# A layer's linear attention, placed inside a neighbour pass of the graph kernel

## The chip, the cores and the metric

The kernel runs on one core of one Trainium2 chip. A core has TensorE (PE; its weight loads are listed as PEld), VectorE (DVE), ScalarE (ACT), GpSimd (POOL) and SyncE (SP). Each runs its own instruction list in order, and they meet through semaphores. The metric is the device time of one execution in microseconds.

## The reference, cut to what matters

A graph transformer with two layers on 3125 nodes of 256 features and 53125 edges. Layer 0 is SAGE, a kernel attention and 16 experts; layer 1 adds a GATv2 of two passes and a linear attention to the layer-normed input, and then 8 experts. Of layer 1, the parts at hand are:

```python
xl, xr = x @ Wl0, x @ Wr0                                   # GATv2, first pass, 2 heads of 64
logit = sum(leaky_relu(xl[src] + xr[dst]) * att0)           # softmax over each node's edges
out = segment_sum(softmax(logit) * xl[src], dst)
q, k, v = split(rmsnorm(x) @ w_qkv)                         # linear attention, 4 heads of 32
k, v = concat(mem_k, k), concat(mem_v, v)
q, k = softmax(q over features) * 32 ** -0.5, softmax(k over nodes)
mixed = rmsnorm((q @ (k.T @ v)) @ w_out + b_out)
x = x + normed + mixed + gat
```

## The kernel before

Nodes lie 128 to a tile, in T = 25 tiles; all data is float32. `build` calls the stages one after the other, each in blocks that end in a barrier over all engines.

`layer1_project` projects the normed rows `g.xn` through the helper `project` (25 steps of a tile: VectorE copies the row, TensorE transposes two halves, ScalarE copies them back, TensorE multiplies, VectorE and ScalarE take the columns, GpSimd stores a table row by an indirect DMA, line 617). Of the 644 output columns 260 belong to the GAT and 384 to q, k and v, scaled by `rn` on the way out (lines 1598 to 1600).

`attention1` follows. A first block takes the maximum of the keys and of each query head, the exponentials, sums 25 tiles of k and v into a context on TensorE (lines 1694 and 1695), masks it by head and folds it into the output weights `wp`. Then `project` runs 25 steps for the output (lines 1708 to 1710: bias, square, sum), and a last block scales by the root of the sums and adds to `g.x` (lines 1723 to 1729, each over all 6400 columns).

`gat` is the neighbour pass, called for table_l and later for table_g. After a small set-up block, its main block goes over lists of neighbours in turns of Q = 8 steps; a step handles four neighbours of 128 nodes. GpSimd issues four indirect gathers (line 1802) into one of eight row slots, free once ScalarE has weighted what lay there eight steps earlier. VectorE takes the maximum with the node's own row (line 1830), the logits (1819), the running maximum and, five steps late, merges the sum (1860). ScalarE takes the exponential two steps late (1870) and weights the rows three steps late (1878); TensorE sums them (1892). SyncE loads the index lists by halves (line 741). `whole_lists` runs turn 0 as straight code and the others as a loop; here there are 15 turns, 120 steps.

## Time and profile before

| | us |
|---|---|
| median of 3 runs (5018.06 to 5025.51) | 5024.88 |
| the profiled execution | 5023.99 |
| its span | 5022.3 |
| TensorE busy | 2760.0 |
| GpSimd busy | 2482.7 |
| VectorE busy | 2169.1 |
| ScalarE busy | 1064.8 |

The span is the time from the first to the last instruction, and the profiled execution's own time lies 1.7 us above it. Busy times are sums over stages of different kinds. Register, branch and semaphore instructions are not counted as busy; "issue" is idle time for which the profile shows no other engine or DMA.

### The profile page before, as it was taken

What the parts mean: (1) busy time and instruction counts of PE and PEld (TensorE: products, weight loads), DVE (VectorE), ACT (ScalarE), POOL (GpSimd) and SP (SyncE); (2) the same over time, 40 slices, a digit from 0 to 9 for tenths busy, and PEclk for the clock granted to TensorE, in tenths of its full rate; (3) what the DMA queues carried; (4) which work ended last, traced back from release to release, by engine and by line L of the source; (5) the groups of instructions that cost most, each with busy time, mean ns of one, the idle gap of its engine ahead of it and who ended that gap; (6) DMA issues with size and microseconds to landing.
All of it is one profiled execution on the core that took longest, in us unless ns stands there. A gap on an engine that the chain in (4) does not pass through costs nothing. (4 is left out here: it accounts for less than half of the span.)

```text
span 5022.3 us, 61019 instructions
## 1 busy us (share of the span) xinstructions
PE 2760.0 (55%) x12556; PEld 2345.5 (47%) x12556; DVE 2169.1 (43%) x8420; ACT 1064.8 (21%) x3818; POOL 2482.7 (49%) x2591
## 2 busy tenths in 40 slices
PE   0028577734899994436991643444434555532781
PEld 0014577733799994325981522333323333321681
DVE  3224545443444443531114464555546666662002
ACT  0001011101222221001110203444423444420230
POOL 2321577774666667022003207777627777724115
PEclk9569555557555555557995855555566777765895
DMA  3010333332322333003452002222304333311542
GB/s 133 7 52 20 75 99 101 100 101 54 83 80 80 82 82 95 12 27 128 145 170 87 17 1 53 56 55 55 50 32 98 98 97 97 97 34 51 142 124 85
DMA packets 221345, 383.60 MB, mean 76 GB/s; under 512 B 79702, under 2 KB 133601, under 8 KB 221151
## 3 DMA queue, kind: packets, MB, share of 16 engines
q0 software_dynamic: 110864, 288.14, 22.2%
q1 hardware_dynamic: 83886, 68.58, 4.7%
q10 hardware_dynamic: 26400, 25.17, 1.5%
q14 instruction: 180, 1.47, 0.1%
q8 instruction: 15, 0.25, 0.0%
HBM read 327.56 MB, written 54.13 MB: 76 GB/s over the span
## 5 line engine op out<-in xcount | busy, mean ns | idle before, releaser
L810 POOL DMA_INDIRECT sage_rows<-table_y,sage_idx x960 | 977.7, 1018 | 427.5 <-issue 283.6
L1892 PE MATMUL g_ps<-g_scaled,ident 128*128 128x132 f32 (+1 forms) x1920 | 624.4, 499 | 796.2 <-ACT g_scaled L1878 796.2
L1892 PEld LDWEIGHTS g_ps<-g_scaled,ident 128*128 128x128 f32 x1920 | 468.3, 302 | 952.9 <-ACT g_scaled L1878 517.8
L1802 POOL DMA_INDIRECT g_rows<-table_l,g_idx x480 | 466.5, 972 | 309.3 <-DMA g_idx<-slots 163.6
L1802 POOL DMA_INDIRECT g_rows<-table_g,g_idx x480 | 524.5, 1093 | 184.2 <-issue 144.7
L1878 ACT ACTIVATE g_scaled<-g_rows,g_weight 128x66 f32<-128x66 f32 (+1 forms) x1920 | 535.4, 361 | 0.3 <-PE g_ps L1892 0.2
L919 PE MATMUL kf_m<-v,kf_feat 128*128 (+2 forms) x2000 | 403.9, 382 | 120.9 <-DVE kf_feat L882 120.9
L919 PEld LDWEIGHTS kf_m<-v,kf_feat 128*128 128x128 f32 (+1 forms) x2000 | 392.3, 311 | 133.8 <-issue 127.3
L993 PEld LDWEIGHTS qf_y<-mix,qf_featT 128*128 128x128 f32 (+1 forms) x2000 | 448.2, 333 | 0.0
L993 PE MATMUL qf_y<-mix,qf_featT 128*128 128x33 f32 (+1 forms) x2000 | 435.2, 390 | 0.0
L1830 DVE TENSOR_TENSOR g_mix<-g_rows,xr 128x536 f32<-128x536 f32 (+1 forms) x240 | 236.3, 984 | 375.2 <-issue 134.2
L1819 DVE CUSTOM_DVE_ANT_0 g_junk<-g_mix,g_att 128x67 f32<-128x67 f32 (+1 forms) x1920 | 388.6, 257 | 1.0 <-issue 0.2
L1350 PE MATMUL e_ps_h<-e_xT,e_wi 128*128 128x128 f32 x2720 | 342.6, 285 | 51.4 <-DMA e_bias_in<-in_L_ffn_b_dram 28.9
L1350 PEld LDWEIGHTS e_ps_h<-e_xT,e_wi 128*128 128x128 f32 x2720 | 332.4, 200 | 72.6 <-DMA e_bias_in<-in_L_ffn_b_dram 31.2
L827 DVE TENSOR_TENSOR sage_rows<-sage_rows 128x512 f32<-128x512 f32 x240 | 166.0, 692 | 424.5 <-DMA sage_rows<-table_y,sage_idx 408.5
L1328 POOL DMA_DIRECT2D e_xin<-sorted_x x112 | 60.4, 539 | 534.0 <-PE e_ps_t L1339 513.4
L575 PE MATMUL p_ps<-p_wt,p_rowT 128*128 128x256 f32 (+3 forms) x900 | 287.4, 470 | 49.5 <-ACT p_rowT L594 49.5
L985 PE MATMUL qf_t<-ident,qf_feat 128*128 128x128 f32 (+1 forms) x1000 | 261.4, 427 | 45.6 <-DVE qf_feat L882 44.5
L882 DVE TENSOR_TENSOR qf_feat<-qf_vals 128x544 f32<-128x544 f32 x200 | 144.4, 722 | 323.0 <-ACT qf_vals L871 267.0
L985 PEld LDWEIGHTS qf_t<-ident,qf_feat 128*128 128x128 f32 (+1 forms) x1000 | 219.0, 252 | 55.3 <-DVE qf_feat L882 34.9
L575 PEld LDWEIGHTS p_ps<-p_wt,p_rowT 128*128 128x128 f32 x900 | 173.2, 211 | 137.4 <-ACT p_rowT L594 80.4
L1870 ACT ACTIVATE g_weight<-g_logits 128x10 f32<-128x10 f32 x240 | 50.6, 211 | 796.4 <-DVE g_logits L1851 796.4
(451 smaller groups left out, 3545.4 us busy)
## 6 DMA issues: line engine op xcount, KB each, us to landing
...
sage_rows<-table_y,sage_idx POOLq DMA_INDIRECT x960, 2.8
...
```

What stands on the lines that cost most here:

```text
L575: last = nc.tensor.matmul(bank(slot)(m)[:, 0:w], rowT[:, slot, b * P:(b + 1) * P], weight[:, b, col:col + w], start=(b == 0), stop=(b == k ...
L810: nc.gpsimd.indirect_dma_start(rows_[:, q % SAGE_RING, u, :], None, table, bass.IndirectOffsetOnAxis(ap=idx[:, q // 4, k:k + 1], axis=0)). ...
L827: v.tensor_tensor(a[:, 0:2, :], a[:, 0:2, :], a[:, 2:4, :], ALU.add).then_inc(paired, 1)
L919: last = nc.tensor.matmul(m[0:w, col:col + HD + 1], feat[:, h % SLOTS, f:f + w], tile(g.v1, i)[:, h * (HD + 1):(h + 1) * (HD + 1)], start= ...
L985: last = nc.tensor.transpose(out, feat[:, h % SLOTS, f:f + w], c.ident[:])
L993: last = nc.tensor.matmul(ps_y[side][:, h * (HD + 1):(h + 1) * (HD + 1)], featT[0:w, h % 2, b * P:(b + 1) * P], g.mix[0:w, h * NB + b, :], ...
L1350: last = nc.tensor.matmul(o, wi[m][:, k, b, hb * P:(hb + 1) * P], xT[:, k, b * P:(b + 1) * P], start=(b == 0), stop=(b == 1))
L1802: nc.gpsimd.indirect_dma_start(rows_[:, q, u, :], None, table, bass.IndirectOffsetOnAxis(ap=idx[:, q // 4, k:k + 1], axis=0)).then_inc(gat ...
L1819: last = v.tensor_tensor_reduce(junk[:, k % 2, u * GAT_HEADS + h, :], mix[:, k % 4, u, a], att[:, a], 1.0, 0.0, ALU.mult, ALU.add, logits[ ...
L1830: v.tensor_tensor(mix[:, q % 4, :, :], rows_[:, q, :, :], nxr[:, bass.ds(t, 1), :].to_broadcast([P, GROUP, F]), ALU.max).then_inc(mixed, 1)
L1878: last = nc.scalar.activation(scaled[:, k % 2, u, h * (C + 2):(h + 1) * (C + 2)], rows_[:, k, u, h * (C + 3):h * (C + 3) + C + 2], ACT.Cop ...
L1892: last = nc.tensor.matmul(ps[k % BANKS][:, 0:W], c.ident[:], scaled[:, k % 2, u, :], start=(u == 0), stop=(u == GROUP - 1))
```

## The change

The columns of q, k and v leave `layer1_project`; their weights stay in `g.w_mix`. `attention1` goes, and a class `Attention1` holds the same operations as single steps for each engine. The first call of `gat` gets it as `mixer`, the second does not. SyncE issues the attention's five loads ahead of the index lists. VectorE, ScalarE and TensorE now run turns 0 to 11 as straight code (`beside_lists`) and the rest as a loop; in each step, after the pass's own part, comes a part of the attention. Turns 0 to 4 take the projection of q, k and v, a tile per step in five of eight steps, spread over four steps (transpose, copy, multiply, take); turn 5 takes the keys and the context, in which the addition of `xn` to `x` is cut in five; turns 6 to 10 the output projection, written over `xn`; turn 11 the norm, cut in five. GpSimd and SyncE keep their loops. Waits are counted by semaphores, and a part's wait stands in the engine's list where the part stands. Shortened:

```diff
-    W = 2 * L + 3 * C1
+    W = 2 * L
...
-                sp.dma_start(wt[:, :, 2 * L:2 * L + C1], k_out(g.w_qkv1[:, 2 * C1:3 * C1])).then_inc(loaded, 16)
-                sp.dma_start(wt[:, :, 2 * L + C1:W], k_out(g.w_qkv1[:, 0:2 * C1])).then_inc(loaded, 16)
+                sp.dma_start(wm[:, :, 0:C1], k_out(g.w_qkv1[:, 2 * C1:3 * C1])).then_inc(loaded, 16)
+                sp.dma_start(wm[:, :, C1:3 * C1], k_out(g.w_qkv1[:, 0:2 * C1])).then_inc(loaded, 16)
...
-            near(v, tile(g.xr, k), bank(1)[:, 0:L], CH)
-            v.tensor_scalar(tile(g.vv, k), bank(1)[:, L:L + C1], tile_col(rn, k), None, ALU.mult)
-            v.tensor_scalar(tile(g.kk, k), bank(2)[:, C1:2 * C1], tile_col(rn, k), None, ALU.mult)
-            return v.tensor_scalar(tile(g.qq, k), bank(2)[:, 0:C1], tile_col(rn, k), None, ALU.mult)
+            return near(v, tile(g.xr, k), bank(1)[:, 0:L], CH)
...
-        project(nc, s, c, "p2", 2, wt, [(0, L), (L, L + C1), (2 * L + C1, 2 * C1)], fill, take_dve, take_act, 0,
+        project(nc, s, c, "p2", 2, wt, [(0, L), (L, L)], fill, take_dve, take_act, 0,
...
-def attention1(nc, s, c, g):
-
...
+class Attention1:
...
+    def load(self, sp):
+
+        g, loaded = self.g, self.loaded
+        sp.dma_start(self.mk[:], g.mem_kv[0].rearrange("h d m -> (h d) m")).then_inc(loaded, 16)
...
+    def earlier(self, eng, sem, t0, p):
+
+        need = t0 + p - (0 if p == 0 else 1)
+        if not (isinstance(need, int) and need <= 0):
+            eng.wait_ge(sem, need)
+
+    def pe(self, pe, phase, t0, q):
+
+        nc, c, g = self.nc, self.c, self.g
+        if phase in ("qkv", "out"):
+            width, turned, copied, product, taken = ((2, self.turned, self.copied, self.product, self.taken) if phase == "qkv" else
+                                                     (1, self.turned2, self.copied2, self.product2, self.taken2))
+            if 2 <= q < UN + 2:
+                p = q - 2
+                pe.wait_ge(copied, t0 + p + 1)
+                self.earlier(pe, taken, t0, p)
+                out = self.ps[p % 2]
+                for b in range(width):
+                    rhs = g.w_mix[:, b, :] if phase == "qkv" else self.wp[:]
+                    last = nc.tensor.matmul(out[:, 0:3 * C1 if phase == "qkv" else D], self.rowT[:, p % 2, b * P:(b + 1) * P], rhs,
+                                            start=(b == 0), stop=(b == width - 1))
+                last.then_inc(product, 1)
+            if q < UN:
+                self.earlier(pe, copied, t0, q)
+                source = (g.xn if phase == "qkv" else g.qq)[:, t0 + q, :]
+                for b in range(width):
+                    last = nc.tensor.transpose(self.ps_t[q % 2][:, b * P:(b + 1) * P], source[:, b * P:(b + 1) * P], c.ident[:])
+                last.then_inc(turned, 1)
+        if phase == "keys":
+            ps = self.ps
+            if q == 1:
+                pe.wait_ge(self.loaded, 80)
+                pe.wait_ge(self.key_max, 1)
...
+            if q == 6:
+                pe.wait_ge(self.k_exp, 2)
+                for t in range(T):
+                    nc.tensor.matmul(ps[0][:, 0:P], g.vv[:, t, :], g.kk[:, t, :], start=(t == 0), stop=False)
+                    nc.tensor.matmul(ps[1][:, 0:1], g.kk[:, t, :], c.ones[:, 0:1], start=(t == 0), stop=False)
+                nc.tensor.matmul(ps[0][:, 0:P], self.mvT[:], self.mkT[:], start=False, stop=True)
+                nc.tensor.matmul(ps[1][:, 0:1], self.mkT[:], c.ones[0:MEM, 0:1], start=False, stop=True).then_inc(self.context, 1)
...
+    def act(self, ac, phase, t0, q):
+
+        nc, g = self.nc, self.g
+        if phase in ("qkv", "out") and 1 <= q < UN + 1:
+            p = q - 1
+            width, turned, copied, product = ((2, self.turned, self.copied, self.product) if phase == "qkv" else
+                                              (1, self.turned2, self.copied2, self.product2))
+            ac.wait_ge(turned, t0 + p + 1)
+            self.earlier(ac, product, t0, p)
+            nc.scalar.copy(self.rowT[:, p % 2, 0:width * P], self.ps_t[p % 2][:, 0:width * P]).then_inc(copied, 1)
+        if phase == "keys":
+            if q == 1:
...
+        if phase == "norm" and q == 0:
+            ac.wait_ge(self.taken2, T)
+            nc.scalar.activation(self.ss[:], self.ss[:], ACT.Sqrt).then_inc(self.rooted, 1)
+
+    def vector(self, ve, phase, t0, q):
+
+        nc, c, g = self.nc, self.c, self.g
+        v = nc.vector
+        if phase == "qkv" and 3 <= q < UN + 3:
+            p, k = q - 3, t0 + q - 3
+            got = self.ps[p % 2]
+            ve.wait_ge(self.product, k + 1)
+            v.tensor_scalar(tile(g.vv, k), got[:, 0:C1], tile_col(g.rn, k), None, ALU.mult)
+            v.tensor_scalar(tile(g.kk, k), got[:, 2 * C1:3 * C1], tile_col(g.rn, k), None, ALU.mult)
+            v.tensor_scalar(tile(g.qq, k), got[:, C1:2 * C1], tile_col(g.rn, k), None, ALU.mult).then_inc(self.taken, 1)
+        if phase == "out" and 3 <= q < UN + 3:
+            p, k = q - 3, t0 + q - 3
+            ve.wait_ge(self.product2, k + 1)
+            v.tensor_tensor(tile(g.xn, k), self.ps[p % 2][:, 0:D], self.bias[:], ALU.add).then_inc(self.added, 1)
+            ve.wait_ge(self.added, k + 1)
+            v.tensor_tensor(self.sq[:], tile(g.xn, k), tile(g.xn, k), ALU.mult).then_inc(self.squared, 1)
+            ve.wait_ge(self.squared, k + 1)
+            settle(ve, c)
+            v.tensor_reduce(tile_col(self.ss, k), self.sq[:], AX, ALU.add).then_inc(self.taken2, 1)
+        if phase == "keys":
+            self.keys(ve, q)
+        if phase == "norm":
+            lk = self.lk_end = self.lk_end or link(ve, self.dve_end)
+            if q == 1:
+                ve.wait_ge(self.rooted, 1)
+                lk(v.tensor_scalar(self.ss[:], self.ss[:], NORM_EPS, None, ALU.max))
+                lk(v.reciprocal(self.ss[:], self.ss[:]))
+            if 1 <= q < UN + 1:
+                a = slice((q - 1) * UN, q * UN)
+                o = g.xn[:, a, :]
+                lk(v.tensor_tensor(o, o, bcast(self.ss[:, a], D), ALU.mult))
+                lk(v.tensor_tensor(o, o, self.gout[:].unsqueeze(1).to_broadcast([P, UN, D]), ALU.mult))
+                lk(v.tensor_tensor(g.x[:, a, :], g.x[:, a, :], o, ALU.add))
+
+    def keys(self, ve, q):
+
+        nc, c, g = self.nc, self.c, self.g
+        v, ps = nc.vector, self.ps
+        lk = self.lk = self.lk or link(ve, self.dve)
+        heads = g.qq[:].rearrange("p t (h d) -> p (t h) d", d=H1)
+        if q < UN:
+            a = slice(q * UN, (q + 1) * UN)
+            v.tensor_tensor(g.x[:, a, :], g.x[:, a, :], g.xn[:, a, :], ALU.add)
+        if q == 0:
...
+        if q == 2:
+            ve.wait_ge(self.loaded, 80)
+            lk(v.tensor_reduce(self.top[:, 0:1], self.mk[:], AX, ALU.max))
+            ve.wait_ge(self.flipped, 1)
...
+        if q == 7:
+            ve.wait_ge(self.context, 1)
+            v.tensor_tensor(self.ctx_m[:], ps[0][:, 0:P], c.head[:].rearrange("p h d -> p (h d)"), ALU.mult).then_inc(self.masked, 1)
+            lk(v.reciprocal(self.z[:], ps[1][:, 0:1]))
+            lk(v.tensor_scalar(self.z[:], self.z[:], float(H1) ** -0.5, None, ALU.mult))
+            ve.wait_ge(self.mixed, 1)
+            lk(v.tensor_scalar(self.wp[:], self.ps_t[0][:, 0:D], self.z[:, 0:1], None, ALU.mult))
+def beside_lists(eng, c, step):
+
+    n = eng.value_load(c.loops[0:1, 0:1], min_val=FLOOR - 1, max_val=MAX_ITERS)
+    each = T // UN
+    for i in range(2 * each + 2):
+        phase, t0 = ("qkv", i * UN) if i < each else ("keys", 0) if i == each else ("out", (i - each - 1) * UN) if i <= 2 * each else ("norm", 0)
+        for q in range(Q):
+            step(i, q, lambda lag: i * Q + q >= lag, phase, t0)
+    with eng.Fori(2 * each + 1, n) as j:
+        for q in range(Q):
+            step(j + 1, q, lambda lag: True, None, 0)
+    return n + 1
+
+
+def gat(nc, s, c, name, g, table, C, acc, nxr, att_w, mixer=None):
...
 
-        def lists(eng, step, drain):
-            n = whole_lists(eng, c, step)
+        def lists(eng, step, drain, more=None):
+
+            def both(i, q, on, phase, t0):
+                step(i, q, on)
+                if phase:
+                    more(eng, phase, t0, q)
+
+            n = beside_lists(eng, c, both) if mixer else whole_lists(eng, c, step)
             for q in range(drain):
                 step(n, q, lambda lag: lag > q)
 
         @block.sync
         def _(sp):
+            if mixer:
+                mixer.load(sp)
             half_lists(sp, c, g, idx, tno, got, listed, mixed)
 
...
+            lists(ve, step, MRG, mixer and mixer.vector)
+            lists(ac, step, WGT, mixer and mixer.act)
+            lists(pe, step, SUM, mixer and mixer.pe)
...
+                g.rn, g.w_mix = sb("rn", [P, T]), sb("w_mix", [P, 2, 3 * C1])
                 layer1_project(nc, s, c, g)
-                attention1(nc, s, c, g)
-            s.close()
-            gat(nc, s, c, "g1", g, g.table_l, C1 // GAT_HEADS, g.att, g.xr, g.att_w0)
+                s.close()
+                gat(nc, s, c, "g1", g, g.table_l, C1 // GAT_HEADS, g.att, g.xr, g.att_w0, Attention1(nc, s, c, g, w))
```

## Rows read from the trace of the kernel before

**Rows 1.** The page: span, and the gathers of the first pass.

```profile
span 5022.3 us, 61019 instructions
...
L1802 POOL DMA_INDIRECT g_rows<-table_l,g_idx x480 | 466.5, 972 | 309.3 <-DMA g_idx<-slots 163.6
```

**Rows 2.** Stretches, us: length, busy PE, PEld, DVE, ACT, POOL; granted clock, DMA share.

```profile
2757.00:2857.10 100.10, 71.71 (x350) 56.19 (x350) 35.79 (x157) 18.33 (x75) 30.81 (x57) 0.93 0.05 17
2857.10:2993.50 136.40, 64.57 (x186) 40.97 (x186) 90.69 (x127) 15.38 (x31) 0.00 (x0) 0.50 0.01 3
3014.00:3649.60 635.60, 253.75 (x960) 217.46 (x960) 337.65 (x2640) 258.12 (x1081) 466.46 (x480) 0.50 0.27 53
```

**Rows 3.** Timeline (start us, duration us, engine, line, operation): ends of the stages.

```profile
2857.11 0.34 SPq L1631 DMA_DIRECT2D la_mk<-in_L_mix_mem_kv_dram  x1
...
2993.51 0.33 SPq L1752 DMA_DIRECT2D g_att<-in_L_gnn_att_dram  x1
...
3016.43 1.00 POOL L1802 DMA_INDIRECT g_rows<-table_l,g_idx  x1 [163.32 <-DMA g_idx<-slots]
...
3022.92 0.72 DVE L1830 TENSOR_TENSOR g_mix<-g_rows,xr 128x536 f32<-128x536 f32 x1 [9.89 <-DMA g_rows<-table_l,g_idx]
...
3627.50 1.34 POOL L1802 DMA_INDIRECT g_rows<-table_l,g_idx  x1 [0.30 <-issue]
```

**Rows 4.** Timeline: VectorE behind a loop head, with GpSimd and TensorE.

```profile
3309.70 0.72 DVE L1830 TENSOR_TENSOR g_mix<-g_rows,xr 128x536 f32<-128x536 f32 x1 [3.81 <-issue]
...
3314.04 0.94 POOL L1802 DMA_INDIRECT g_rows<-table_l,g_idx  x1 [0.30 <-issue]
...
3315.16 0.72 DVE L1830 TENSOR_TENSOR g_mix<-g_rows,xr 128x536 f32<-128x536 f32 x1 [0.50 <-issue]
3315.29 1.41 POOL L1802 DMA_INDIRECT g_rows<-table_l,g_idx  x1 [0.30 <-issue]
...
3319.24 0.72 DVE L1830 TENSOR_TENSOR g_mix<-g_rows,xr 128x536 f32<-128x536 f32 x1 [0.50 <-issue]
...
3319.88 2.12 PE L1892 MATMUL g_ps<-g_scaled,ident 128*128 128x132 f32 x8 [1.89 <-ACT g_scaled L1878]
```

**Rows 5.** Timeline: the attention's chain on VectorE, and TensorE's first context product.

```profile
2857.16 0.15 DVE L1643 TENSOR_SCALAR la_pen<-valid 128x1 f32<-128x1 f32 x1 [5.47 <-PEq L530]
...
2870.07 0.15 DVE L1652 TENSOR_REDUCE la_top<-la_mk 128x1 f32<-128x4 f32 x1
...
2876.31 3.48 DVE L1663 TENSOR_REDUCE la_qm<-qq 128x100 f32<-128x3200 f32 x1
...
2879.55 0.80 PE L1694 MATMUL la_ps<-kk,vv 128*128 128x128 f32 x2 [7.64 <-ACT la_mkT L1681]
...
2880.63 3.49 DVE L1665 TENSOR_TENSOR qq<-qq,la_qm 128x3200 f32<-128x3200 f32 x1
...
2902.08 0.29 DVE L1668 TENSOR_TENSOR la_ctx_m<-la_ps,head 128x128 f32<-128x128 f32 x1 [17.96 <-PE la_ps L1697]
...
2903.76 0.48 DVE L1673 TENSOR_SCALAR la_wp<-la_ps,la_z 128x256 f32<-128x256 f32 x1 [0.80 <-PE la_ps L1699]
```

**Rows 6.** Timeline: one step of the output projection, first operation of the norm.

```profile
2907.88 0.42 DVE L1708 TENSOR_TENSOR la_o<-p_ps,la_bias 128x256 f32 x1 [2.17 <-PE p_ps L575]
...
2908.90 0.42 DVE L1710 TENSOR_REDUCE la_ss<-la_sq 128x256 f32 x1
...
2964.54 6.83 DVE L1723 TENSOR_TENSOR x<-x,xn 128x6400 f32<-128x6400 f32 x1 [0.32 <-PEq L530]
```

**Rows 7.** Line 617, the projections' stores: durations (ns), first and last start.

```profile
L617 POOL DMA_INDIRECT table_l<-p_yout,p_where x25: 978/980/1079, 2767.8 to 2852.1; - x25
L617 POOL DMA_INDIRECT table_g<-p_yout,p_where x25: 981/983/1064, 3664.6 to 3726.7; - x25
```

**Rows 8.** Timeline: one step of the projection before the pass.

```profile
2769.18 0.34 DVE L1598 TENSOR_SCALAR vv<-p_ps,p_rn 128x128 f32 x1
...
2769.37 2.45 PE L575 MATMUL p_ps<-p_wt,p_rowT 128*128 128x130 f32 x12 [0.46 <-ACT p_rowT L594]
```

More of the change, by code:

```diff
@@ L1581, in _ @@
                 for b in range(2):
-                    v.tensor_scalar(wt[:, b, 2 * L:W], wt[:, b, 2 * L:W], gp[:, b:b + 1], float(D) ** 0.5, ALU.mult, ALU.mult)
+                    v.tensor_scalar(wm[:, b, :], wm[:, b, :], gp[:, b:b + 1], float(D) ** 0.5, ALU.mult, ALU.mult)
                 ve.wait_ge(act, 1)
@@ new lines, in __init__ @@
+        self.rowT, self.sq = sb("rowT", [P, 2, D]), sb("sq", [P, D])
+        self.ps_t = [x.enter_context(nc.psum_tensor(f"la_ps_t{n}", [P, 512], F32)) for n in range(2)]
+        self.ps = [x.enter_context(nc.psum_tensor(f"la_ps{n}", [P, 512], F32)) for n in range(2)]
+        self.loaded = s("la_loaded")
+        self.turned, self.copied, self.product, self.taken = (s("la_qkv_" + n) for n in ("turned", "copied", "product", "taken"))
+        self.turned2, self.copied2, self.product2, self.taken2, self.added, self.squared = (
+            s("la_out_" + n) for n in ("turned", "copied", "product", "taken", "added", "squared"))
@@ new lines, in __init__ @@
+        self.dve, self.dve_end, self.flipped, self.spread, self.context, self.mixed = (
+            s("la_" + n) for n in ("dve", "dve_end", "flipped", "spread", "context", "mixed"))
+        self.key_max, self.q_ready, self.q_exp, self.scaled, self.k_ready, self.k_exp, self.masked, self.rooted = (
+            s("la_" + n) for n in ("key_max", "q_ready", "q_exp", "scaled", "k_ready", "k_exp", "masked", "rooted"))
+        self.lk, self.lk_end = None, None
+    def load(self, sp):
+        g, loaded = self.g, self.loaded
+        sp.dma_start(self.mk[:], g.mem_kv[0].rearrange("h d m -> (h d) m")).then_inc(loaded, 16)
+        sp.dma_start(self.mv[:], g.mem_kv[1].rearrange("h d m -> (h d) m")).then_inc(loaded, 16)
+        sp.dma_start(self.wout[:], g.w_out1).then_inc(loaded, 16)
+        sp.dma_start(self.bias[:], g.b_out1[None, :].to_broadcast([P, D])).then_inc(loaded, 16)
+        sp.dma_start(self.gout[:], g.g_out1[None, :].to_broadcast([P, D])).then_inc(loaded, 16)
@@ new lines, in earlier @@
+    def earlier(self, eng, sem, t0, p):
[28 more added lines that the diff above has]
+                pe.wait_ge(self.key_max, 1)
+                nc.tensor.transpose(ps[0][:, 0:P], self.km[:], c.ident[:])
+                nc.tensor.transpose(ps[0][0:MEM, P:2 * P], self.mk[:], c.ident[:])
+                nc.tensor.transpose(ps[0][0:MEM, 2 * P:3 * P], self.mv[:], c.ident[:]).then_inc(self.flipped, 1)
+            if q == 3:
+                pe.wait_ge(self.scaled, 1)
+                nc.tensor.matmul(ps[1][:, 0:C1], c.ones[:], self.diag[:], start=True, stop=True).then_inc(self.spread, 1)
+            if q == 6:
[6 more added lines that the diff above has]
+            if q == 7:
+                pe.wait_ge(self.masked, 1)
+                nc.tensor.matmul(self.ps_t[0][:, 0:D], self.ctx_m[:], self.wout[:], start=True, stop=True).then_inc(self.mixed, 1)
@@ L1861, in step @@
                     last.then_inc(merged, 1)
-            lists(ve, step, MRG)
+            lists(ve, step, MRG, mixer and mixer.vector)
         @block.scalar
@@ L1880, in step @@
                     last.then_inc(weighted, 1)
-            lists(ac, step, WGT)
+            lists(ac, step, WGT, mixer and mixer.act)
         @block.tensor
@@ L1893, in step @@
                     last.then_inc(summed, 1)
-            lists(pe, step, SUM)
+            lists(pe, step, SUM, mixer and mixer.pe)
 def gat1_finish(nc, s, c, g):
```

140 lines of the change are left out of this document (36 added, 104 removed).

## The prediction

> **What bounds the kernel now.** The program runs on one core, so I read the page for its span [rows 1] and then go by stages, because its average busy shares mix stages with different limits. The table of stretches [rows 2] shows three that the change touches. In the first (layer-1 projection) TensorE works near the upper of its two clock levels (0.93 granted, 2.4 GHz being 1). In the second, 136.40 us long, GpSimd does nothing at all and TensorE stands at 0.50, the lower level (1.2 GHz): this is the linear attention, a chain of single steps between VectorE, ScalarE and TensorE. In the third, the first neighbour pass, 635.60 us, all four engines are partly idle, TensorE at 0.50. Which one sets its pace is seen from single instructions. GpSimd issues 480 gathers [rows 1], from 3016.43 to 3627.50 [rows 3]: 611.1 us over 479 intervals, 1.276 us each, 5.10 us per step of four. Of its 309.3 us idle, 163.6 lie before the first gather and the rest is 0.30 us of issue between neighbours [rows 1]: it hardly waits for anybody, so it is the bound.
>
> How much room has VectorE beside it? At the head of a loop turn it lost 3.81 us to issue, then had rows waiting for it and ran at its own speed: its steps begin at 3315.16 and 3319.24, **4.08 us** apart [rows 4]. So a step has about 1.0 us of free VectorE time, a turn of eight 8.2, out of which the loop head takes back some 3.8. That is the budget for the woven work.
>
> **What is taken out.** From the first load of the attention to the first load of the pass: 2993.51 − 2857.11 = **136.4 us** [rows 3]. The block end and semaphore clearing inside it exist once afterwards too, behind the projection, so I count all of it as gone.
>
> The projection's 25 steps also shrink: 260 of 644 output columns stay, three of five VectorE copies go. Now its stores run from 2767.8 to 2852.1, 84.3 us over 24 intervals, 3.51 each; the projection after the pass, through the same helper, with 516 output columns but one transposed half in place of two, takes 62.1, 2.59 each [rows 7]. The new one needs 2 × 128 + 2 × 260 = 776 columns through TensorE per step, that one 128 + 516 = 644. Between 2.59 and 2.59 × 776/644 = 3.12 I take 2.8: a gain of 0.71 × 24 = **17 us**, between 9 and 22. A step shorter than 2.59 I exclude, since GpSimd's store and its landing remain; one near 3.12 is what a fall to the lower clock level would give.
>
> **What is added ahead of the pass.** SyncE now issues five loads before the index lists; the first gather waits for those. One issue is 0.34 us [rows 3], five of them 1.7; I take **2 us**, between 1 and 5 as the loads may hold the list up in landing too.
>
> **Weaving, turns 0 to 4 (projection of q, k, v).** Five of eight steps get a VectorE part of three reads from the product, 0.34 each [rows 8], 1.0 us. VectorE must wait for the product, and the next step's work is queued behind that wait. TensorE begins its part of a step 4.72 us after VectorE began it (3319.88 against 3315.16), and sums four 132-column products in 2.12 at the lower level [rows 4]; at that price 768 columns cost 3.1 more, at the projection's price (1288 columns in 2.45 at the upper level [rows 8]) 1.5. VectorE, a step later, may read after 4.72 + 2.12 + 3.1 = 9.9 us and is done at 10.9: two steps in 10.9, so 5.5 per heavy step. A turn is 5 × 5.5 + 3 × 4.08 = 39.7, under GpSimd's 40.8. The cover is the gather, and it holds with 1 us to spare: **0 us**, with up to 3 us of lag handed on.
>
> **Turn 5 (keys).** VectorE's order is the program's. Eight light steps are 32.6. The five adds are together the old 6.83 [rows 6]. Step 0 gets the stretch from 2857.16 to 2870.07, 12.9; steps 2 and 4 that from 2870.07 to 2876.31, 6.2; step 5 that from 2876.31 to the end of the multiply at 2880.63 + 3.49, 7.8 [rows 5]. Step 7 so begins 7 × 4.08 + 6.8 + 12.9 + 6.2 + 7.8 = 62.3 us after step 0, step 6 at 58.2. In step 6 TensorE first sums (4.72 + 2.12) and then does the context, from 2879.55 to 2902.08, 22.5 us [rows 5]: it ends at 87.5. In step 7 TensorE's sum comes first (2.12), and then the chain from the mask at 2902.08 to the scaled weights at 2903.76 + 0.48, 2.2 [rows 5]. The turn ends at **92 us** for VectorE against 40.8 for GpSimd, an excess of 51. VectorE stands idle over 20 us of it, since it sits at the wait for the context with nothing else it may do. If TensorE rose to the upper level there, up to 11 us of this would go; the same loop stood at 0.50 before.
>
> How much of 51 does GpSimd feel? Its rows buffer has eight slots, freed by ScalarE's weighting three steps late, so a step's gathers may start once VectorE is some 4.7 us into the step five earlier. In the even flow, a step is read 3022.92 − 3016.43 = 6.5 us after its first gather [rows 3]. The lead can grow from 6.5 to 5 × 5.1 − 4.7 = 20.8: **14 us** are absorbed, about 37 stall GpSimd at once.
>
> **Turns 6 to 10 (output projection).** A heavy step adds three operations on VectorE, from 2907.88 to 2908.90 + 0.42, 1.44 us [rows 6]; the product is narrower than before and is there in time. 8 × 4.08 + 5 × 1.44 = 39.8: again just under 40.8, so 5 us of lag are caught up in five turns.
>
> **Turn 11 (norm).** Three operations of 6.83 us [rows 6], cut in five, are 20.5, with the root's small steps 21: the turn takes 53.6, an excess of 13. ScalarE reloads its function table there twice; it has time.
>
> **The last three turns** are the old loop: 32.6 + 3.8 = 36.4 against 40.8, so 13 us come back. In sum VectorE is late by 51 + 13 − 5 − 13 = 46; by the buffer's side GpSimd loses 37 and then 13 + 14 − 5 − 14 = 8, 45. With 2 us of lag handed on, **48 us** longer.
>
> One more price can be seen. A gather issued at 3315.29, inside VectorE's two-input maximum of 3315.16 to 3315.88, took 1.41 us where the one before took 0.94 [rows 4]; it ended 0.82 after that maximum did. The woven adds and multiplies hold a gather up likewise, some 20 of 1.4 us by 0.2 each and three of 3.5 by 2 each; nearly all fall into turns in which GpSimd waits anyway, so the sum takes nothing. The Trainium skill, in "SBUF — State Buffer", section "Who interferes with whom", says that a VectorE instruction with two inputs in SBUF contends with a GpSimd instruction that reads SBUF, and that the later one blocks; the rows agree. If by that rule all these delays counted, some 10 us would be added, which my range holds.
>
> **The sum**, against the profiled execution of 5023.99 us (the median of three is 5024.88, the same within 0.9): 5023.99 − 136.4 − 17 + 2 + 48 = 4920.6, say **4921**.
>
> **The rivals.**
> 1. The pass stretches less. What speaks for it: 0.5 us of a light VectorE step are register reads, which a queue of woven work can cover, and TensorE may reach the upper level. VectorE then catches up sooner, the loss is GpSimd's 37 alone, or 26 with a quick context: 4899 to 4910.
> 2. VectorE becomes the bound in the heavy steps. The margin in turns 0 to 4 and 6 to 10 is 1 us. If waits between engines make a heavy step 7.0, a turn is 5 × 7.0 + 12.2 = 47.2, 6.4 over, in ten turns 64, less the 14 that the buffer absorbs and the 5 that I counted as caught up: about 4921 + 55 = 4976. It decides from 5.7 us per heavy step on.
> 3. Slower: instruction supply. VectorE's program grows from two copies of eight steps to thirteen, with the same on TensorE and ScalarE. Jumping into code cost VectorE 3.81 us at 3309.70 [rows 4]. If straight code stalled like that three times per turn, 11 turns lose 33 × 3.81 = 126 us more than forecast and the time is 5047; it decides from 27 stalls on. Against it: turn 0 is straight code already, and there the maximum at 3022.92 waits for rows [rows 3], not for issue. The Trainium skill, in "Runtime: NRT & Kernel Launch", section "Instruction fetch mechanics", says that prefetch is sequential and a taken branch breaks it; by that, too, the straight code is the safe side, as these two rows have it.
>
> **How the numbers follow.** Forecast, 4905 to 4945: 0.60. Rival 1: 0.18. Rival 2, from 4945 up: 0.16. Rival 3: 0.06. The range takes in rivals 1 and most of 2: 4892 to 4975. About 0.2%, 10 us, is what a measurement of this kernel can tell from no change. Faster 0.93, same 0.01, slower 0.06.
>
> **What would show it.** Right: the stretch of 136 us without GpSimd is gone; gathers keep 1.25 to 1.28 us in turns 0 to 4; one hole of some 35 to 40 us in GpSimd's row about 260 us into the pass, while TensorE does 50 context products; a second, smaller one in the norm turn; the pass some 680 us long. Wrong: gathers spread out in all woven turns (rival 2), VectorE idle by issue in straight code (rival 3), or a hole under 25 us (rival 1).

## The result, and the profile after

| | before | changed |
|---|---|---|
| median, us (range) | 5025.19 (5018.06 to 5025.56) | 4905.29 (4900.5 to 4907.27) |
| span of the profiled execution | 5022.3 | 4904.8 |

The ratio is 0.9763, 95% interval 0.9746 to 0.978. The page of the changed kernel gives its span and the gathers; of the 199.0 us that GpSimd idles ahead of these gathers, 31.0 now lie before the first, where [rows 1] had 163.6.

```profile
span 4904.8 us, 60289 instructions
...
L1886 POOL DMA_INDIRECT g_rows<-table_l,g_idx x480 | 480.6, 1001 | 199.0 <-issue 140.4
```

Stretches of the changed kernel, columns as in [rows 2]. They run from the projection's first load to the first gather, over the gathers of steps 0 to 39 (turns 0 to 4), 40 to 53, 54 to 91, 92 to 99, and from there to the end of the last gather. GpSimd runs ahead of VectorE, so what VectorE's turn 5 delays are gathers of up to step 53.

```profile
2739.70:2864.10 124.40, 61.04 (x260) 48.88 (x260) 44.11 (x177) 20.40 (x78) 30.92 (x57) 0.57 0.08 24
2864.10:3066.20 202.10, 104.90 (x416) 75.19 (x416) 121.21 (x897) 82.61 (x346) 153.38 (x160) 0.70 0.30 55
3066.20:3169.90 103.70, 50.80 (x213) 45.39 (x213) 66.61 (x293) 30.48 (x110) 66.69 (x56) 0.52 0.18 38
3169.90:3363.30 193.40, 101.47 (x394) 80.52 (x393) 140.82 (x939) 91.26 (x386) 147.03 (x152) 0.61 0.29 55
3363.30:3410.50 47.20, 12.60 (x49) 10.88 (x48) 37.80 (x159) 12.79 (x54) 35.37 (x32) 0.50 0.23 47
3410.50:3513.00 102.50, 47.11 (x178) 40.11 (x177) 61.27 (x477) 47.08 (x198) 78.10 (x80) 0.50 0.36 54
```

The count in the last of the busy columns (GpSimd) is that of gathers, so each row gives a price per step. 160 gathers in 202.1 us are 5.05 us per step: turns 0 to 4 cost nothing. 56 gathers in 103.7 are 32.3 us more than 14 steps at 5.1 (71.4). Steps 54 to 91 run at 5.09. Steps 92 to 99, the norm, take 47.2, 6.4 too many. From the first gather to the last, the timeline rows below give 3511.72 − 2864.12 = 647.6 us, against 611.1 before [rows 3].

```profile
2857.47 0.33 SPq L1636 DMA_DIRECT2D la_mk<-in_L_mix_mem_kv_dram  x1
...
2861.18 0.33 SPq L741 DMA_DIRECT2D g_idx<-slots  x1
...
2864.12 1.00 POOL L1886 DMA_INDIRECT g_rows<-table_l,g_idx  x1 [30.99 <-DMA g_idx<-slots]
...
3072.66 0.72 DVE L1914 TENSOR_TENSOR g_mix<-g_rows,xr 128x536 f32<-128x536 f32 x1 [0.48 <-DMA g_rows<-table_l,g_idx]
...
3083.49 3.48 DVE L1764 TENSOR_REDUCE la_qm<-qq 128x100 f32<-128x3200 f32 x1
3083.70 0.94 POOL L1886 DMA_INDIRECT g_rows<-table_l,g_idx  x1 [0.30 <-issue]
...
3087.00 3.49 DVE L1765 TENSOR_TENSOR qq<-qq,la_qm 128x3200 f32<-128x3200 f32 x1
3087.44 3.86 POOL L1886 DMA_INDIRECT g_rows<-table_l,g_idx  x1 [0.30 <-issue]
...
3155.17 0.29 DVE L1787 TENSOR_TENSOR la_ctx_m<-la_ps,head 128x128 f32<-128x128 f32 x1 [21.57 <-PE la_ps L1687]
...
3159.55 0.72 DVE L1914 TENSOR_TENSOR g_mix<-g_rows,xr 128x536 f32<-128x536 f32 x1 [0.91 <-DVE la_wp L1791]
3163.18 0.72 DVE L1914 TENSOR_TENSOR g_mix<-g_rows,xr 128x536 f32<-128x536 f32 x1 [0.42 <-issue]
...
3164.75 0.94 POOL L1886 DMA_INDIRECT g_rows<-table_l,g_idx  x1 [20.30 <-ACT g_scaled L1962]
...
3511.72 0.94 POOL L1886 DMA_INDIRECT g_rows<-table_l,g_idx  x1 [0.30 <-issue]
```

Three things are to be seen. Turn 5 lasts from 3072.66 to 3159.55 on VectorE, 86.9 us, 21.6 of them at the wait for the context. GpSimd has one hole, 20.3 us. And a gather that starts 0.44 us into the two-operand subtraction of 3087.00 takes 3.86 us where the one inside the reduction ahead takes 0.94; below, such a gather is called held up. So the 32.3 us show two faces: a hole of 20, and some 12 in gathers held up. The projection's stores show the other gain:

```profile
L617 POOL DMA_INDIRECT table_l<-p_yout,p_where x25: 978/979/1076, 2762.5 to 2832.2; - x25
```

69.7 us over 24 intervals, 2.90 each, against 3.51 [rows 7].

### The profile page after: what moved, and what is told of

Read it like the earlier page. It is cut to its first block and busy times, and to the rows that moved or that the text cites. A ratio compares the mean times of both kernels' runs of the same rounds, so it can differ in the third digit from the quotient of the medians.

```text
span 4904.8 us, 60289 instructions
## 1 busy us (share of the span) xinstructions
PE 2740.5 (56%) x12606; PEld 2328.6 (47%) x12606; DVE 2160.7 (44%) x8411; ACT 1068.0 (22%) x3843; POOL 2494.1 (51%) x2591
## 5 line engine op out<-in xcount | busy, mean ns | idle before, releaser
L1976 PE MATMUL g_ps<-g_scaled,ident 128*128 128x132 f32 (+1 forms) x1920 | 588.0, 475 | 716.8 <-ACT g_scaled L1962 716.7
L1976 PEld LDWEIGHTS g_ps<-g_scaled,ident 128*128 128x128 f32 x1920 | 437.8, 281 | 881.7 <-ACT g_scaled L1962 585.3
L1886 POOL DMA_INDIRECT g_rows<-table_g,g_idx x480 | 522.4, 1088 | 184.1 <-issue 142.6
L1886 POOL DMA_INDIRECT g_rows<-table_l,g_idx x480 | 480.6, 1001 | 199.0 <-issue 140.4
L1350 PEld LDWEIGHTS e_ps_h<-e_xT,e_wi 128*128 128x128 f32 x2720 | 331.6, 200 | 74.0 <-DMA e_bias_in<-in_L_ffn_b_dram 31.8
L575 PE MATMUL p_ps<-p_wt,p_rowT 128*128 128x256 f32 (+3 forms) x800 | 263.8, 484 | 50.0 <-ACT p_rowT L594 50.0
L575 PEld LDWEIGHTS p_ps<-p_wt,p_rowT 128*128 128x128 f32 x800 | 160.7, 233 | 134.0 <-ACT p_rowT L594 82.1
```

The costliest lines, as they stand in the source:

```text
L575: last = nc.tensor.matmul(bank(slot)(m)[:, 0:w], rowT[:, slot, b * P:(b + 1) * P], weight[:, b, col:col + w], start=(b == 0), stop=(b == k ...
L1350: last = nc.tensor.matmul(o, wi[m][:, k, b, hb * P:(hb + 1) * P], xT[:, k, b * P:(b + 1) * P], start=(b == 0), stop=(b == 1))
L1886: nc.gpsimd.indirect_dma_start(rows_[:, q, u, :], None, table, bass.IndirectOffsetOnAxis(ap=idx[:, q // 4, k:k + 1], axis=0)).then_inc(gat ...
L1976: last = nc.tensor.matmul(ps[k % BANKS][:, 0:W], c.ident[:], scaled[:, k % 2, u, :], start=(u == 0), stop=(u == GROUP - 1))
```

## The experiments

The second pass, which no kernel here changes, spent 512.1 to 524.5 us in its own 480 gathers from profile to profile: 522.4 in the changed kernel, but 512 to 514 in all kernels with a turn for the context and in two others. So some 10 us of those kernels' lead in total time lie outside the woven pass, for a reason that stays open, and where 10 us matter I go by the rows of the first pass. A time given as a ratio is against the kernel before on the same chip.

**A short context.** Is the hole the wait for the context?

```diff
-                for t in range(T):
+                for t in range(1):
                     nc.tensor.matmul(ps[0][:, 0:P], g.vv[:, t, :], g.kk[:, t, :], start=(t == 0), stop=False)
```

> Leaves out 24 of the 25 tiles of the context sum, so its output is not the attention's; nothing else is changed. The changed kernel takes 4905 us; gathers 40 to 54 take 103.8 us there for a free 71.4, and VectorE stands 21.6 us at its wait for the context sum. Theory: that wait sets most of the loss. The sum of 25 tiles at 0.85 us falls to about 1.7 us, turn 5 on VectorE goes from 86.9 to about 67 us, the ring takes up 14 of the 26 left over, and gathers 40 to 54 take 82 to 86 us: 4884 to 4888 us. Rival: the gathers are held up by VectorE's long adds, subtractions and multiplies themselves, and the wait lies beside that: 4896 to 4906 us.

Ratio 0.9725 (0.9709 to 0.9741), about 19 us below the changed kernel. Steps 40 to 53:

```profile
3068.50:3152.30 83.80, 30.41 (x117) 25.25 (x117) 67.09 (x296) 30.73 (x111) 66.73 (x56) 0.54 0.22 47
```

83.8 us as the theory had it. The 12.4 us left equal the time of the gathers held up, but also what VectorE's row of work asks for: turn 5 there is 66.7 us, and 66.7 − 40.8 − 14 = 11.9 (40.8 is what a turn's gathers take, 14 what the ring of eight row slots takes up by the prediction). Two explanations fit.

**A turn for the context.**

```diff
+        if phase == "ctx":
...
+            if q == 0:
+                pe.wait_ge(self.k_exp, 2)
+            if q < 7:
+                for t in range(4 * q, min(4 * q + 4, T)):
...
-    for i in range(2 * each + 2):
+    for i in range(2 * each + 3):
```

> The whole attention is computed. The context sum gets a turn of its own, four tiles per step on TensorE, and the output projection and the norm come one turn later; the rest of turn 5 stays. Theory: VectorE needs 86.9 - 21.6 - 2.8 = 62 us for turn 5 and 8 x 3.65 + 3 = 32 us for the next, 94 against 81.6 us of gathers, and the ring's 14 us of lead cover the difference; what stays are the gathers that the long operations hold up, about 12 us of the 32: 4883 to 4890 us. Rival: four tiles per step (3.4 us beside 2.1 for the neighbour sums, TensorE at its lower level) make TensorE late in each step, and a turn of light steps takes 44 us or more: 4895 to 4910 us.

Ratio 0.97 (0.9684 to 0.9716), 4879.6 against 5029.6. Steps 40 to 53 (GpSimd's waits for weighted rows fall from 27.5 us, longest 20.3, to 7.6, longest 1.5):

```profile
3067.65:3151.15 83.50, 34.88 (x153) 30.20 (x153) 69.62 (x315) 34.16 (x124) 66.42 (x56) 0.53 0.22 47
```

The hole is gone and the attention is whole; the rival, a late TensorE, is out. In these steps GpSimd waits for no row slot longer than the 0.30 us between any two gathers, so the 12.1 us left lie in long gathers. The time is a miss: 0.97 is some 4874 us on the changed kernel's scale, where I expected 4883 to 4890. The first pass is 23.0 us shorter than the changed kernel's, which would be 4882; the rest lies in the second pass.

**Operands in PSUM, with the changed kernel's order.** Are held-up gathers a loss of their own?

```diff
+        qm = self.ps_t[1][:, 256:256 + T * HEADS1]
...
-            v.tensor_tensor(heads, heads, bcast(self.qm[:], H1), ALU.subtract).then_inc(self.q_ready, 1)
+            v.tensor_tensor(heads, heads, bcast(qm, H1), ALU.subtract).then_inc(self.q_ready, 1)
...
-            v.tensor_tensor(g.kk[:], g.kk[:], self.mrow[:].unsqueeze(1).to_broadcast([P, T, C1]), ALU.subtract).then_inc(self.k_ready, 1)
+            v.tensor_tensor(g.kk[:], g.kk[:], ps[1][:, 0:C1].unsqueeze(1).to_broadcast([P, T, C1]), ALU.subtract).then_inc(self.k_ready, 1)
```

> The changed kernel with the operands in PSUM alone: the context sum stays in step 6 of turn 5. Theory: in turn 5 VectorE's row of work (86.9 us) sets the loss, and gathers that are no longer held up only come sooner to the hole in which they wait for VectorE: gathers 40 to 54 still take 99 to 105 us, with a hole of 30 us or more in place of the one of 20, and only the norm gains 3 to 5: 4898 to 4903 us. Rival: hold-ups and hole are losses beside each other: 10 us fewer in turns 5 and 6, and 4 in the norm: 4888 to 4893 us.

Ratio 0.9762 (0.9746 to 0.9779), the changed kernel's own. The subtraction of q with the gathers beside it, the stretch of steps 40 to 53, and GpSimd's waits (total, times, longest):

```profile
3090.30 3.49 DVE L1767 TENSOR_TENSOR qq<-qq,la_ps_t 128x3200 f32<-128x3200 f32 x1
3090.75 0.94 POOL L1888 DMA_INDIRECT g_rows<-table_l,g_idx  x1 [0.30 <-issue]
3092.00 0.94 POOL L1888 DMA_INDIRECT g_rows<-table_l,g_idx  x1 [0.30 <-issue]
```

```profile
3069.55:3173.20 103.65, 51.23 (x213) 45.64 (x213) 66.50 (x293) 30.53 (x110) 57.27 (x56) 0.51 0.18 38
```

```profile
POOL g_rows L1888 <- ACT g_scaled L1964: 36.3, 19, 23.4
```

The operation is as long as before, but the gathers beside it take 0.94 us, and GpSimd is busy 57.3 us in place of 66.7. Still the 56 gathers take 103.65: what the gathers saved came back as waiting, 36.3 us in place of 27.5. The rival falls: hold-ups and hole are no sum. VectorE's row of work sets the end, and a gather may be slow while it waits anyway. Two details missed: the longest wait is 23.4 us and not 30 or more, as 5.6 us of waiting came earlier, and the norm's gain of 3 to 5 us did not come (46.9 us in place of 47.2). There the multiplications no longer hold a gather up, but the adds that are left hold theirs up to 1.59 us in place of 1.22.

**Both together, and the loads behind the lists.**

> The kernel with the context sum in a turn of its own, and besides: the small operand that is spread over the long subtractions and multiplications (the maxima and reciprocal sums of q, the key maximum, the norm's reciprocals and its gains) is in PSUM and no longer in SBUF. The amount of work stays. On the scale on which the changed kernel takes 4905 us, the kernel with the context turn takes 4875 and loses 13 us in turns 5 and 6 and 7 in the norm. Theory: with one operand in PSUM they hold up no gather; the adds to x still do, 2 to 4 us in all: turns 5 and 6 lose 3 us, the norm 2 to 4, 4858 to 4866 us. Rival: it is the length of the VectorE operation that holds a gather up, or its write into SBUF: no change, 4872 to 4878 us.

> As the kernel with the operands in PSUM, and besides the five loads of the attention are issued behind the first index lists and no longer ahead of them. Theory: from SyncE's first issue to the first gather it took 6.6 us in the changed kernel and 2.4 before, so 4 us come back, 3 to 5 less than that kernel, 4854 to 4862 us on the scale on which the changed kernel takes 4905. Rival: the list's own landing or the start of the other engines takes that time anyway: within 1 us of that kernel.

The first: ratio 0.9692 (0.9676 to 0.9708), the second 0.9696 (0.968 to 0.9712). Steps 40 to 53 of the first:

```profile
3066.10:3147.00 80.90, 30.82 (x130) 26.59 (x129) 68.38 (x308) 32.06 (x115) 57.59 (x56) 0.54 0.23 49
```

A miss: 80.9 where I expected some 74, and by the ratios 4870 and 4872 us where I expected 4858 to 4866 and 4854 to 4862. VectorE's steps 40 and 46 there, and a wait of GpSimd's behind step 46:

```profile
3072.51 0.72 DVE L1928 TENSOR_TENSOR g_mix<-g_rows,xr 128x536 f32<-128x536 f32 x1 [1.01 <-DMA g_rows<-table_l,g_idx]
...
3126.24 0.72 DVE L1928 TENSOR_TENSOR g_mix<-g_rows,xr 128x536 f32<-128x536 f32 x1 [0.78 <-DVE qq L1792]
```

```profile
3131.46 0.94 POOL L1900 DMA_INDIRECT g_rows<-table_l,g_idx  x1 [5.64 <-ACT g_scaled L1976]
```

With the context's wait gone, VectorE is latest not at the end of turn 5 (61.5 us) but at its step 46: 53.7 us for six steps, and 53.7 − 6 × 5.1 − 14 = 9.1, with 9.5 lost. So VectorE's row came up behind the hold-ups. The late loads cut GpSimd's wait for its first list from 31.64 to 27.76 us, 3.9 as expected, which the total time doesn't resolve.

```diff
     body(0, True)
+    if then:
+        then(sp)
```

**Spread over the turns.** VectorE's work itself is moved:

```diff
+        if phase == "qkv" and q == 1:
+            a = slice(t0, t0 + UN)
+            v.tensor_tensor(g.x[:, a, :], g.x[:, a, :], g.xn[:, a, :], ALU.add)
...
+    def context_end(self, ve, q):
...
+        if q == 1:
+            ve.wait_ge(self.q_exp, 1)
+            lk(v.tensor_reduce(qm, heads, AX, ALU.add))
+            lk(v.reciprocal(qm, qm))
+        if q == 3:
+            lk(v.tensor_tensor(heads, heads, bcast(qm, H1), ALU.mult))
...
+                for t in range((q - 1) * UN, q * UN):
+                    last = v.scalar_tensor_tensor(g.xn[:, t, :], g.xn[:, t, :], self.ss[:, t:t + 1], self.ps_t[0][:, 128:128 + D], ALU.mult, ALU.mult)
```

> As the kernel with late loads and operands in PSUM, and VectorE's extra work is spread: the five adds to x come one per turn in turns 0 to 4 (step 1), the sums and the scaling of q go into the turn of the context sum (steps 1 and 3), and the norm's two multiplications become one operation per tile with the tile's reciprocal as scalar. Theory: VectorE's row of work sets the losses that are left. Turn 5 falls from 63.7 to about 48 us on VectorE, the next turn rises from 30.3 to 38, together 5 us over the gathers' 81.6, which the ring's lead covers: gathers 40 to 54 take 72 to 75 us in place of 80.9; a norm step falls from 8.45 to about 7.7 us, and steps 88 to 104 lose 4 us less. Turns 0 to 4 pay up to 3 us for gathers that the adds hold up. In sum 8 us less than that kernel: 0.968 of the kernel before, 0.9665 to 0.9695. Rival: those losses are gathers slowed by VectorE's work wherever it lies, and only move: 0.9695 or more.

Ratio 0.9684 (0.9671 to 0.9697), 4871.1 against 5031.5: faster than both kernels, the intervals of this and of the changed kernel lie apart. Its pass from first to last gather, and steps 40 to 53:

```profile
2861.55:3478.00 616.45, 315.54 (x1251) 248.68 (x1250) 422.08 (x2774) 264.24 (x1092) 470.47 (x480) 0.61 0.31 55
...
3067.70:3138.25 70.55, 30.62 (x137) 25.86 (x137) 56.42 (x285) 30.95 (x112) 53.45 (x56) 0.58 0.27 56
```

Turn 5 is 48.4 us on VectorE, under 40.8 + 14, and the 14 steps run at 5.04 us. (The 63.7 us that I expected it to fall from are 61.5 in that kernel's trace.) Turns 0 to 4 pay 4 us for the adds (206.2). The pass is 5 us longer than without any attention, and 31.3 shorter than in the changed kernel; the rest of the lead in time is the second pass, 512.1 us here.

**One part alone.** q, k and v in the projection as before; turns 0 to 4 empty.

```diff
-        phase, t0 = ("qkv", i * UN) if i < each else ("keys", 0) if i == each else ("out", (i - each - 1) * UN) if i <= 2 * each else ("norm", 0)
+        phase, t0 = (None, 0) if i < each else ("keys", 0) if i == each else ("out", (i - each - 1) * UN) if i <= 2 * each else ("norm", 0)
```

> One part alone: q, k and v are computed in the layer-1 projection as before (644 columns, five copies), turns 0 to 4 of the pass carry nothing, the rest of the attention is woven as in the changed kernel. Theory: the weaving of turns 0 to 4 costs the pass nothing (5.05 us per step there), so only the projection's 14.6 us come back: 4905 + 14.6 = 4920 us, 4915 to 4925, and light steps in this straight code leave gathers at 5.05 to 5.1 us per step. Rival: the woven projection costs the pass something after all, in lag handed on to turn 5 and in gathers held up, 5 to 14 us: then the time is 4905 to 4914 us.

Ratio 0.9797 (0.9781 to 0.9814), some 17 us above the changed kernel. Up to the first gather, turns 0 to 4, and steps 40 to 53:

```profile
2739.65:2880.75 141.10, 71.73 (x350) 56.26 (x350) 62.81 (x252) 19.83 (x77) 30.72 (x57) 0.80 0.07 21
2880.75:3082.10 201.35, 74.47 (x280) 63.72 (x280) 102.86 (x826) 75.76 (x321) 152.58 (x160) 0.50 0.31 55
3082.10:3185.60 103.50, 49.88 (x209) 45.59 (x209) 65.65 (x290) 31.34 (x113) 66.00 (x56) 0.50 0.18 38
```

The first is 16.7 us longer than in the changed kernel (124.4), the others are the same (202.1, 103.7): the removed columns are worth 16.7, and their weaving costs under 1.

**Heavier steps.** How much more would turns 0 to 4 have held?

```diff
+            v.tensor_reduce(self.qm[:, 0:80], g.x[:, 0:10, :].rearrange("p t (h d) -> p (t h) d", d=H1), AX, ALU.max)
             v.tensor_scalar(tile(g.vv, k), got[:, 0:C1], tile_col(g.rn, k), None, ALU.mult)
```

> In each of the 25 heavy steps of turns 0 to 4 VectorE does one maximum more over 2560 values of x, about 2.7 us, with one operand; its result is overwritten later. Theory: VectorE's steps in the program's order are the limit (heavy 4.75 + 2.75 = 7.5 us, light 3.65): a turn takes 3 x 3.65 + 5 x 7.5 = 48.5 us against GpSimd's 40.8, five turns lose 38 us, and the ring's 14 us only put off what turn 5 then asks for: 4905 + 38 = 4943 us, 4935 to 4950. Rival: what counts is VectorE's idle time, 58 us of the 161 between 2905 and 3066 us, and work fits into it wherever it lies: 25 x 2.75 = 69 us, 11 more than 58: 4905 to 4917 us.

Ratio 0.9789 (0.9766 to 0.9812), 13 us above the changed kernel, though the intervals overlap; the pass is 14.9 us longer. That lies between theory and rival. Starts of two turns on VectorE, the stretches of steps 0 to 39 and 40 to 53, and the context sum:

```profile
2966.50 0.70 DVE L1915 TENSOR_TENSOR g_mix<-g_rows,xr 128x536 f32<-128x536 f32 x1
...
3012.68 0.71 DVE L1915 TENSOR_TENSOR g_mix<-g_rows,xr 128x536 f32<-128x536 f32 x1
```

```profile
2867.30:3079.10 211.80, 108.75 (x390) 78.81 (x390) 165.78 (x846) 76.71 (x320) 155.18 (x160) 0.66 0.30 53
3079.10:3191.15 112.05, 48.90 (x239) 40.92 (x239) 86.30 (x372) 36.95 (x136) 62.72 (x56) 0.62 0.17 35
3164.80:3177.00 12.20, 12.20 (x103) 12.19 (x102) 0.48 (x2) 1.75 (x8) 6.60 (x7) 0.93 0.24 46
```

VectorE did become the bound, at 46.2 us per turn, and turns 3 and 4 lose time. But four of the five heavy steps rose to 6.5 us, not 7.5: 3.65 + 1.02 + 2.81 = 7.48 was too dear by 1.0. (The first of each turn takes 8.7, of which VectorE waits 2.0 for TensorE's product.) Part of that is seen: the 0.42 us of issue ahead of a light step's maximum (3163.18 in the changed kernel) is missing ahead of 2966.50; probably the register reads run beside the longer work. So five turns lose 27 us against 5 × 40.8, not 38. And the context gave 11 back: TensorE, at 0.50 in the changed kernel, was granted 0.93, three tiles into the sum a tile fell from 0.85 to 0.45 us, and VectorE waited 12.1 us.

**A busy TensorE.** That level, on purpose:

```diff
+            if q in (2, 4, 5, 6):
+                for _ in range(8):
+                    nc.tensor.matmul(self.ps_t[1][:, 0:P], c.ident[:], c.ident[:], start=True, stop=True)
             if q == 6:
                 pe.wait_ge(self.k_exp, 2)
```

> The changed kernel, with eight products of 128 columns more on TensorE in each of the steps 2, 4, 5 and 6 of turn 5, the last eight right ahead of the context sum; their result is not used. In the changed kernel the context sum ran at a granted clock of 0.50, 0.85 us per tile, and VectorE waited 21.6 us for it; in the kernel with heavier steps TensorE rose to its upper level three tiles into the sum, 0.45 us per tile, and the wait was 12.1 us. Theory: TensorE's level during the sum depends on what it did just before, and the added products bring it to the upper level: 0.45 us per tile, a wait of 11 to 14 us, gathers 40 to 54 in 92 to 97 us in place of 103.8, 4893 to 4898 us on the scale on which the changed kernel takes 4905. Rival: the level does not follow that work; the tiles stay at 0.85 us and the wait is 21 to 26 us, 4905 to 4910 us.

Ratio 0.9748 (0.9733 to 0.9763). Steps 40 to 53, and VectorE's wait:

```profile
3070.75:3164.95 94.20, 47.16 (x278) 42.88 (x277) 66.96 (x295) 30.57 (x110) 66.73 (x56) 0.70 0.20 42
```

```profile
DVE la_ctx_m L1790 <- PE la_ps L1690: 13.3, 1, 13.3
```

As the theory had it: 9.5 us fewer by work that nobody uses, with 0.45 us per tile of the sum in place of 0.85. VectorE's turn 5 is 77.3 us, and 77.3 − 40.8 − 14 = 22.5, with 22.8 lost.

**Three kinds of operation beside the gathers.**

```diff
+        if q in (0, 2) and (phase, t0 // UN) in (("qkv", 1), ("qkv", 2)):
+            more = g.x[:, 0:10, :]
+            v.tensor_tensor(more, more, more, ALU.max)
+        if q in (0, 2) and (phase, t0 // UN) in (("qkv", 3), ("qkv", 4)):
+            v.tensor_reduce(self.qm[:, 0:80], g.x[:, 0:10, :].rearrange("p t (h d) -> p (t h) d", d=H1), AX, ALU.max)
+        if q in (0, 2) and (phase, t0 // UN) in (("out", 3), ("out", 4)):
+            more = g.x[:, 0:10, :]
+            v.tensor_scalar(more, more, 1.0, None, ALU.mult)
```

> Extra VectorE work that changes no value that is used: in steps 0 and 2 of turns 1 and 2 a maximum of 2560 values of x with itself (two operands in SBUF, about 2.7 us), in steps 0 and 2 of turns 3 and 4 a maximum over the same values (one operand, 2.8 us), in steps 0 and 2 of turns 9 and 10 a multiplication of them by 1 (one operand, at most 2.7 us). In the changed kernel these turns take 40.1 to 40.75 us, and VectorE has the time for all three kinds. Theory: only an operation with two operands in SBUF holds up gathers, to 0.8 us behind its own end, on average some 1.9 us each: turns 1 and 2 take 43.5 to 45 us, turns 3, 4, 9 and 10 stay at 40 to 41, the kernel at 4905 + 8 = 4913 us. Rival: any long VectorE operation holds gathers up: all six turns 43 to 45 us, 4925 us or more. Second rival: VectorE's time in the turn sets it and not its kind: all six stay below 41.5 us, 4905 to 4908 us.

Ratio 0.9762 (0.9746 to 0.9778). Turns 1 and 2, 3 and 4, 9 and 10, with 64 gathers each, and one operation of each kind with a gather that starts inside:

```profile
2913.05:3001.75 88.70, 53.17 (x188) 38.61 (x188) 61.72 (x386) 36.68 (x155) 69.22 (x64) 0.65 0.33 51
3001.75:3083.85 82.10, 48.25 (x187) 34.79 (x187) 61.62 (x388) 37.73 (x159) 62.57 (x64) 0.68 0.29 55
3281.00:3365.60 84.60, 42.54 (x158) 33.45 (x158) 62.00 (x395) 36.40 (x158) 65.11 (x64) 0.56 0.30 53
```

```profile
2966.64 2.82 DVE L1736 TENSOR_TENSOR x<-x 128x2560 f32<-128x2560 f32 x1
2966.80 3.47 POOL L1894 DMA_INDIRECT g_rows<-table_l,g_idx  x1 [0.30 <-issue]
...
3011.34 2.81 DVE L1738 TENSOR_REDUCE la_qm<-x 128x80 f32<-128x2560 f32 x1
3011.80 0.95 POOL L1894 DMA_INDIRECT g_rows<-table_l,g_idx  x1 [0.30 <-issue]
...
3335.37 1.49 DVE L1741 TENSOR_SCALAR x<-x 128x2560 f32<-128x2560 f32 x1
3335.66 2.00 POOL L1894 DMA_INDIRECT g_rows<-table_l,g_idx  x1 [0.30 <-issue]
```

With the two-operand maxima a turn takes 44.4 us, with the reductions 41.0. The one-operand multiplication was a miss: it, too, held gathers up (42.3 us per turn), though it takes only 1.49 us. Here GpSimd is the bound, so hold-ups count: the pass is 12.2 us longer than in the changed kernel (659.8). The total time does not show it, as the second pass is some 9 us shorter.

## Why the prediction came out as it did

The time, 4905.3, lies in the range but some 16 us under the 4921 that was added up: at the lowest edge of the forecast's 4905 to 4945, and inside rival 1's 4899 to 4910. By its own terms, in the profiled executions:

- *The attention's stage and the projection, −136.4 − 17.* From the projection's first load to the first gather the stretch fell by 149.6 us with the loads in it. The projection alone is the 16.7 of the one part alone. **Right.**
- *The loads, +2.* From SyncE's first issue (2857.47) to the first gather it takes 6.6 us; before, the index list was issued at 3014.06, 2.4 us ahead of it. The five issues cost 3.7 with a last one of 1.31, not five of 0.34; **mis-sized** by 2, inside 1 to 5.
- *Turns 0 to 4, 0.* **Right**: the weaving cost under 1; its steps were dearer on paper than on the chip.
- *Turn 5, 92 us on VectorE, 37 of stall.* The mechanism held: the wait for the context, at 0.50 granted, and the ring's 14 us. The turn was 86.9 us and the stall 32.3. **Mis-sized: the light step of 4.08 us**, which I took behind a loop head and used for straight code. There it is 3.63 (3159.55 to 3163.18); in the same kernel's loop, steps 97 to 102 take 3.80 to 4.35. The six light steps ahead of the context are 2.7 of the 5.1 us; the attention's own pieces ahead of it were 1.8 shorter, the context and what follows 0.6.
- *Turns 6 to 10, 5 us caught up; norm, 8.* By the same step price an output turn took 37.1 us in place of 39.8 as long as VectorE was behind, and the ring was full again ahead of the norm. By my sum the norm then costs 13 − 14, nothing; it cost 6.4. **The step that failed is that I took VectorE's delay at the end of the turn**, where two light steps had won some of it back. It counts where it is largest: from step 88 to step 94 VectorE takes 50.3 us (below), and 50.3 − 6 × 5.1 − 14 = 5.7. Two errors against each other made 8 look good.
- *Together +48.* It was 647.6 − 611.1 = 36.5, **mis-sized** by 11.5: 4.7 in turn 5, 1.6 in the norm, 3 that I had put down for lag and rounding, and 2.2 since the gathers elsewhere ran a little under 5.1 us per step. The profiled span fell by 117.5, the sum had 103.4; of the 14.1 between them these are 11.5, stages that the change doesn't touch are 4.4 (2.7 ahead, 1.7 behind), and 1.8, mostly the loads, go the other way.

```profile
3349.98 0.72 DVE L1914 TENSOR_TENSOR g_mix<-g_rows,xr 128x536 f32<-128x536 f32 x1 [0.47 <-issue]
...
3400.29 0.72 DVE L1914 TENSOR_TENSOR g_mix<-g_rows,xr 128x536 f32<-128x536 f32 x1 [0.78 <-DVE x L1747]
```

One rule, put together after the runs, accounts for seven kernels. There are two candidates for the loss in steps 40 to 53. One is VectorE's row: the time from its step 40 to the step where it is latest, less 5.1 per step and the ring's 14. The other is the gathers held up: GpSimd's busy time above the 53.45 of the spread kernel, where none is, less the 0.9 by which that kernel runs under 5.1 per step. In us:

| | VectorE from step 40 | its row | gathers held up | loss: 56 gathers less 71.4 |
|---|---|---|---|---|
| operands in PSUM alone | 86.9 to step 48 | 32.1 | 2.9 | 32.3 |
| changed kernel | 86.9 to step 48 | 32.1 | 12.3 | 32.3 |
| busy TensorE | 77.3 to step 48 | 22.5 | 12.4 | 22.8 |
| short context | 66.7 to step 48 | 11.9 | 12.4 | 12.4 |
| context turn | 53.7 to step 46 | 9.1 | 12.1 | 12.1 |
| context turn, PSUM | 53.7 to step 46 | 9.1 | 3.2 | 9.5 |
| spread | 48.4 to step 48 | 0 | −0.9 | −0.9 |

The loss is the larger of the two, to 0.4 us, and not their sum. The late loads (9.1 by the row, 9.5 lost), the one part alone (31.8, 32.1) and, less closely, the three kinds (32.2, 33.2) fit as well. The kernel with heavier steps lies outside the rule: it enters turn 5 with VectorE 25.6 us behind the first gather of its step in place of 6.4, so the ring has no 14 us left.

*Gathers held up.* The prediction left them out, as GpSimd waits there anyway; the PSUM kernel shows that for turn 5. Their size was put too low: the three operations of 3.5 us made gathers of 3.86, 4.05 and 4.16 us, about 3 too long each and not 2. The Trainium skill, "SBUF — State Buffer", section "Who interferes with whom", says that VectorE contends with GpSimd through a second SBUF input or in a two-port mode, that a reduction doesn't, and that the later of the two blocks; the rows of the three kinds and of the PSUM operand agree, 3.47 and 2.00 us against 0.95 and 0.94.

*The rivals.* Rival 1 holds in its number and is half right in its reason: VectorE did catch up sooner, and behind woven work the issue ahead of its maximum is gone, as the heavier steps show; but the context was not quick, and the norm cost 6.4 on top of turn 5. My sign for it, a hole under 25 us, was a poor one: the hole was 20.3, yet the loss 32.3, since held-up gathers fill part of it. Rival 2 is out for this change and real beyond it: with heavy steps of 6.5 us and more VectorE was the bound. Rival 3 is out. VectorE's issue waits ahead of its maximum (total, times, longest) are small:

```profile
DVE g_mix L1914 <- issue: 22.7, 48, 1.3
```

The 1.3 us stand at the head of a loop turn (3441.28); in the twelve turns of straight code the longest is 1.1, against 3.81 behind one loop head before [rows 4].
